# h of the third and fourth batch turned by VectorE's blocks, in steps spread over the end of the batch before

## The edit

`FIRST_BY_BLOCKS` goes from 4 to 2, so batches 2 and 3 are turned by blocks and DMAs as well, and TensorE's `turn_h` is left for batch 1 alone. For these two batches the normalisation stands at the end of VectorE's step c = 2 of batch i = n-2 (steps 2 and 6; it stood at the end of steps 4 and 8), the block transpose of tile 0 in step c = 3 before the attention output is gathered, and that of tile 1 at the end of step c = 3. Batches 4 to 7 keep their order. ScalarE takes the high part of batch 2's hT once the q and k of step 3 are made.

```diff
-        FIRST_BY_BLOCKS = 4
+        FIRST_BY_BLOCKS = 2
+        SPREAD = 4
...
-                    act.wait_ge(filled["qk"], count_of(n * PAIRS - 1, 1))
+                    act.wait_ge(filled["qk"], count_of((n - 1 if n == 2 else n) * PAIRS - 1, 1))
                 else:
                     act.wait_ge(filled[kind], filled_count(kind, n, part))
-                if kind == "ht" and 2 <= n < FIRST_BY_BLOCKS:
-                    act.wait_ge(filled["qk"], count_of(n * PAIRS - 1, 1))
...
+            def turn_quads(n, t):
+                if n > FIRST_BY_BLOCKS:
+                    dve.wait_ge(h_turned_ready, (n - FIRST_BY_BLOCKS) * QUADS * QUADS * 16)
+                dve.wait_ge(h_ready, n * NT + t + 1)
+                dve.transpose(h_blocks[:, :, t, :], h[:, t, :].rearrange("p (k m) -> p k m", k=DC)).then_inc(h_blocks_ready, 1)
...
+                if c == 3 and i + 2 < SPREAD:
+                    turn_quads(i + 2, 0)
                 if g >= 1:
                     omain_of(g - 1)
...
                 if 1 <= g and g + 2 <= LAST:
                     drain_both("qk", g + 2)
-                if c == 3 and FIRST_BY_BLOCKS <= i + 2 < NB:
-                    n = i + 2
-                    normalise(h, xr[:, n % RING, :, :], mv1, rs1, rs1_ready, h_ready, n)
-                    if n > FIRST_BY_BLOCKS:
-                        dve.wait_ge(h_turned_ready, (n - FIRST_BY_BLOCKS) * QUADS * QUADS * 16)
+                if c == 2 and i + 2 < SPREAD:
+                    if i == 0:
+                        dve.wait_ge(filled["ht"], 2 * 2)
+                    normalise(h, xr[:, (i + 2) % RING, :, :], mv1, rs1, rs1_ready, h_ready, i + 2)
+                if c == 3 and i + 2 < SPREAD:
+                    turn_quads(i + 2, 1)
+                if c == 3 and SPREAD <= i + 2 < NB:
+                    normalise(h, xr[:, (i + 2) % RING, :, :], mv1, rs1, rs1_ready, h_ready, i + 2)
                     for t in range(NT):
-                        dve.wait_ge(h_ready, n * NT + t + 1)
-                        dve.transpose(h_blocks[:, :, t, :], h[:, t, :].rearrange("p (k m) -> p k m", k=DC)).then_inc(h_blocks_ready, 1)
-                if c == 0 and 1 <= i and i + 1 < FIRST_BY_BLOCKS:
-                    normalise(h, xr[:, (i + 1) % RING, :, :], mv1, rs1, rs1_ready, h_ready, i + 1)
+                        turn_quads(i + 2, t)
```

## The computation

```python
h = relu(layernorm(x))
q, k, v = h @ Wq + bq, h @ Wk + bk, h @ Wv + bv        # 512 x 512 weights
s = q @ k.T / 8 + (1 - adj) * -1e9                      # per head
x = x + (softmax(s) @ v) @ Wo + bo
h = relu(layernorm(x))
x = x + (adj @ h) @ W1 + b1
```

## The kernel as it stood

| | before |
|---|---|
| time, median of 3 runs | 339.96 us |
| the profiled execution | 340.38 us |
| its span on the slowest core | 338.6 us |
| PE, PEld busy | 98%, 92% |
| DVE, ACT, POOL busy | 73%, 66%, 53% |
| 64-row transposes of h on TensorE | 48 |
| normalisation of h on VectorE, one tile, median | 0.54 us |
| 32 x 32 block transpose on VectorE, one tile, median | 0.68 us |
| DMAs of h's blocks | 64, median 2.0 us to landing |

### One profiled run, no edit

The page is one execution under the profiler, slowest core; times in us unless marked ns, Lnnn a source line. Parts: engine busy times, 40 slices in busy tenths (PEclk is TensorE's granted clock), DMA queues, the critical chain, the costliest instruction groups (busy, mean ns, idle before and its releaser), DMA issues.

```text
span 338.6 us, 10980 instructions; the slowest of 8 cores (337.6 to 338.6 us)
## 1 busy us (share of the span) xinstructions
PE 331.7 (98%) x4511; PEld 313.0 (92%) x4511; DVE 247.3 (73%) x700; ACT 222.2 (66%) x583; POOL 180.4 (53%) x213
## 2 busy tenths in 40 slices
PE   8899999999999999999999999999999999999996
PEld 7889999999999999999999999999999999999885
DVE  3787878688779864988469886698658763768663
ACT  2788877677877476674766658674766756775340
POOL 2174856665387726373294724765254642874341
PEclk9999999999999999999999999999999999999999
DMA  6978600000002023200240012400230001000103
GB/s 154 270 187 215 176 2 2 2 3 4 2 2 33 2 41 86 66 3 10 39 128 16 2 22 41 131 2 3 38 91 2 3 22 44 1 2 2 64 0 126
DMA packets 28362, 17.23 MB, mean 51 GB/s; under 512 B 18060, under 2 KB 22680, under 8 KB 28312
## 3 DMA queue, kind: packets, MB, share of 16 engines
q1 hardware_dynamic: 28152, 16.00, 18.4%
q0 software_dynamic: 160, 0.52, 0.9%
HBM read 10.23 MB, written 4.19 MB: 43 GB/s over the span
## 4 chain that ended last, share of the span: by engine, by line
PE 86%; DVE 4%; SPq 3%; DMA 2%; ACT 2%; issue 1%; POOL 1%; POOLq 0%; ACTq 0%; DVEq 0%
PE dense L912 37%; PE dense L856 24%; PE probT L1017 9%; PE score L998 7%; PE probT L980 4%; DMA xr<-L_gnn_Wv 2%; PE dense L1136 2%; SPq L259 1%; PE score L1136 1%; PE dense L1153 1%; DVE hT_lo L599 1%; SPq L269 1%; DVE pT_lo L599 1%; ACT prob L553 1%; PE score L835 0%
## 5 line engine op out<-in xcount | busy, mean ns | idle before, releaser
L402 POOL TENSOR_TENSOR prob<-prob,rtotal 128x512 f32<-128x512 f32 x64 | 65.8, 1042 | 71.1 <-DVE rtotal L672 71.0
L553 ACT ACTIVATE prob<-logit,low 128x256 f32<-128x256 f32 x128 | 64.3, 504 | 31.1 <-DVE low L725 30.4
L856 PE MATMUL dense<-hT_hi,wq_hi 64*128 64x256 f32 x208 | 58.3, 280 | 0.1
L856 PE MATMUL dense<-hT_hi,wk_hi 64*128 64x256 f32 x208 | 58.2, 280 | 0.0
L856 PE MATMUL dense<-hT_hi,wk_lo 64*128 64x256 f32 x208 | 57.8, 278 | 0.0
L856 PE MATMUL dense<-hT_hi,wq_lo 64*128 64x256 f32 x208 | 57.7, 278 | 0.0
L856 PE MATMUL dense<-hT_lo,wk_hi 64*128 64x256 f32 x208 | 57.6, 277 | 0.0
L856 PE MATMUL dense<-hT_lo,wq_hi 64*128 64x256 f32 x208 | 57.6, 277 | 0.0
L690 DVE SCALAR_TENSOR_TENSOR omain<-probT,bias_cols,orest 64x256 f32<-64x256 f32 x64 | 30.6, 478 | 32.1 <-ACT orest L495 30.9
L725 DVE CUSTOM_DVE_ANT_0 logit<-score,mask 128x256 f32<-128x256 f32 x128 | 48.4, 415 | 6.4 <-PE score L998 6.4
L361 POOL TENSOR_TENSOR oT_lo<-omain,oT_hi 128x256 fp32r<-128x256 f32 x32 | 23.7, 741 | 49.9 <-ACT oT_hi L499 49.9
(11 more groups left out here) (199 smaller groups left out, 1108.6 us busy)
## 6 DMA issues: line engine op xcount, KB each, us to landing
xr<-x SPq DMA_DIRECT2D x7, 512.0 KB, 4.3
out<-xr SPq DMA_DIRECT2D x7, 512.0 KB, 3.0
h<-h_blocks SPq DMA_DIRECT2D x64, 32.0 KB, 2.0
stage<-L_gnn_Wq SPq DMA_DIRECT2D x4, 256.0 KB, 6.3
stage<-L_gnn_Wk SPq DMA_DIRECT2D x4, 256.0 KB, 6.6
xr<-L_gnn_Wv SPq DMA_DIRECT2D x2, 512.0 KB, 7.8
stage<-L_gnn_Wo SPq DMA_DIRECT2D x4, 256.0 KB, 5.0
stage<-L_gnn_weight SPq DMA_DIRECT2D x4, 256.0 KB, 7.0
```

The source lines that it names most:

```text
L402: pool.tensor_tensor(prob[:, e, :, :], prob[:, e, :, :], rtotal[:, e * NT:(e + 1) * NT].unsqueeze(2).to_broadcast((P, NT, N)), ALU.mult).t ...
L553: act.activation(prob[:, e, t, :], logit[:, e, t, :], ACT.Exp, bias=low[:, k:k + 1], scale=-1.0, accum_out=total[:, k:k + 1]).then_inc(exp ...
L856: mm = pe.matmul(accs[part][:, 0:N], (wq, wk)[part][s][own, k, cols(c)], hT_of(n // PAIRS)[m][own, k, :], start=(phase == 0 and k == 0 and ...
```

## On the chip

New time over old: 1.022, so slower.

The changed kernel took 347.71 us (median of 6 runs, 346.66 to 348.75) against 340.16 us before (6 runs in the same comparison): a ratio of 1.022, 95% interval 1.0199 to 1.0242. It is 7.5 us slower. In two executions further down, one of the kernel before (375.93 us) and one of the kernel with both edits (354.80 us), cores of one die ran at a mean clock of 0.82 to 0.91 of full speed, and these two are left out of the ratios.

A forecast was written before the change was run, and what follows sets the result against it. TensorE, busy for 98% of the span, was taken to set the time. 339.96 less 1.1 gain, plus 1.1 stall in step 3, plus 0.1 for block transposes and transfers, was written as 340.0; forecast 339.9 us, range 338.9 to 341.0 us.

The forecast's parts named there:

- What is saved: TensorE: two transpose stretches go, 1.0 us, and score waits for hT_lo in steps 6 and 10, 0.6 us; expected gain 1.1 us.
- the block transposes and transfers: Block transposes and transfers have a step or more of slack; 0.1 us was counted for them.
- The stall in step 3: Third batch's normalisation waits for GpSimd's scale until 42.84, so pT_lo ends 1.98 us later; TensorE stalls about 1.1 us.
- That hT_lo would cost little more: Steps 6 and 10: hT_lo starts somewhat earlier beside GpSimd's additions; third batch returns perhaps 0.3 of 0.8 us, fourth nearly all.
- The strongest way to slower: VectorE's step 3 delay passes to the next steps' softmax, step 6 returns nothing: 341.0 us; slower by over 0.2% had 0.23.
- TensorE's wait of 0.2 us for pT_lo: Step 6: TensorE already waits a little for pT_lo, as VectorE arrives last there; used to limit the third batch's gain.

The follow-up runs named there:

- both edits: The changed kernel with bo of batches 0, 1, 2 added in steps 4, 7, 12 and batch 0's second-layer h low part zeroed: 339.64 us, ratio 0.9965.

## Afterwards

### Why the prediction was wrong

The forecast was 339.9 us, between 338.9 and 341.0 us, most likely no difference. Measured: 347.7 us against 340.2 us, 7.5 us slower. The main cause is a chain: VectorE's operations on SBUF meet GpSimd's in step 3, 6 and 10 of the loop, TensorE stands idle there for 5.6 us in all (2.3, 1.5 and 1.8 us), and after two of these stalls, those of step 3 and 10, its clock falls to half for a while on most cores. With four pieces of GpSimd's work taken out of the way (the additions of the bias bo for three batches made later, and the low part of the second layer's h of one batch set to zero and so left out) and the change itself unaltered, the kernel took 339.64 us. The kernel before took 340.86 us in the same comparison, and 341.10 us with the same edits.

- **What is saved was right.** I counted 1.0 us of transposes and 0.6 us of waits for the score banks, and 0.1 us for the block transposes and transfers. The waits are gone from the trace, and with those GpSimd edits in both kernels the block route was 1.5 us faster than the kernel before.
- **The stall in step 3 was seen, and sized at half.** I had 1.1 us from a late rs (GpSimd's scale of the layer norm) and a normalisation of 1.1 us. The wait for rs came as predicted, but the normalisation took 2.32 us beside two GpSimd operations, and TensorE stood idle for 2.3 us. With GpSimd's first addition of bo moved from before rs to two steps later, rs was early, the normalisation took 1.42 us and the stall was gone.
- **That hT_lo would cost little more was wrong.** hT_lo is VectorE's low part of the turned h. I said that it reads and writes beside GpSimd's additions, but put no longer duration on it: the third batch was to give back 0.3 us of its 0.8 us, and the fourth nearly all, as a whole product stands before the attention there. It doubled, from 1.29 to 2.71 and 2.77 us, and TensorE met it earlier than I looked: not at the attention but at the next q and k products. These wait for hT_lo itself and for VectorE's low parts of the q and k before, which stand behind hT_lo in VectorE's queue and empty the banks that the products are written to. That was 1.5 and 1.8 us of stall. With GpSimd's additions moved and that one low part replaced by a memset, hT_lo was back at 1.29 us and the two stalls, 3.3 us together, shrank to 0.4 us.
- **The clock was missing from the sum.** I added stalls as if each cost its own length. Core 0, without a dip, ended 3.4 us later than before; over the 6 runs span times clock lay between 340.6 and 343.1 us on every core. But the time is that of the slowest core, whose span was 344.8 to 347.0 us. So about 4.6 of the 7.5 us are clock dips (the slowest core's median span of 345.9 us less 341.3 us), and the stalls less the gain are about 3 us. The Trainium skill, "TensorE: Matmul & The Clock Gate", section "Part 1: The HAM clock gate (the "warmup" mystery)", describes a clock of two levels that falls to half when TensorE has been idle; the trace agrees with the two levels, 1.00 and 0.50, and shows the fall behind an idle time of 2.0 us.
- **The strongest way to slower named too little.** It had VectorE's delay passed on to later softmax steps, at 341.0 us. The delay did not travel: in the changed kernel TensorE has no wait above 0.3 us for VectorE after step 10. What came was new contention in two other steps, and the clock.
- **Two smaller slips.** I placed TensorE's wait of 0.2 us for pT_lo, the low part of the turned probabilities, in step 6. In the kernel before it lies in the last steps:

```profile
314.40 0.39 PE L1017 MATMUL probT<-pT_hi,v 64*128 64x256 f32 x2 [0.19 <-DVE pT_lo L599]
```

In step 6 only the weight loads waited for pT_lo, 0.3 us. And the terms add up to 340.06 us, where I wrote 340.0 and then forecast 339.9 us. Neither matters beside 7.5 us.

The rows of before had the warning: hT_lo of batches 4 to 7, made from SBUF, took 0.68 to 1.19 us a half and 0.93 us at the median, against 0.68 us from PSUM. TensorE did not wait for it there, and the prediction took no size from these rows.

What stays open: why core 0 kept its clock through the same idle times is not settled by these runs. In the profiled execution of the changed kernel core 4 also had a wait of 1.8 us and a clock of 0.74 in its windows from 30 to 35 us, before the new code acts, so one of its three dips does not come from the stalls described here. With both edits one core had a wait of 1.76 us at the same product, kept its clock at 1.00 there and ended at 338.7 us where the others had 336.1 to 337.1 us. Its cause is open, and so is a rest in the sum: stalls of 5.6 us less a gain of 1.6 us would be 4.0 us, and core 0 measured 3.4 us.

### What to carry to other kernels

When an operand moves from PSUM to SBUF, price the instruction by its slowest occurrence beside the other engine that works in SBUF, and list what that engine does at the new time. Then follow the in-order queue behind it to the first thing that the bounding engine needs, which may be a different tile. Where TensorE sets the time, a stall can cost more than its length: here one of about 2 us with a dip behind it cost a core nearly twice that (2.0 and some 1.7 us), and of eight cores the slowest counts. An exchange of 1.6 us of TensorE's work for stalls of the same sum is then a loss wherever a dip follows.

### What was not expected of the hardware

- Two `scalar_tensor_tensor` of 128 x 512 float32 with both inputs in SBUF took 1.29 us with GpSimd quiet and 2.71 us beside two of GpSimd's tensor-tensor additions, which went from 2.55 to 3.00 us. With one input in PSUM they took 1.29 us, of which 0.94 us ran beside the same additions. Two `tensor_scalar` took 1.0 us at their quickest and 2.32 us beside GpSimd; started before the same GpSimd operations they took 1.42 us.
- Idle times of TensorE of 1.8 to 2.3 us were followed by the half clock on some cores and not on others in the same execution: with only the stall of step 3, or only those of step 6 and 10 left, on six of eight cores. A dip lowered a core's mean clock by 0.005 and cost it some 1.5 to 2 us.
